# Two graph attention layers: the order of work between the layers, and where the low halves of v are made

**Profile.** One profiled execution on the slowest core, in us unless ns is written; L12 is line 12 of the kernel. 1 busy time (PEld: TensorE's weight loads), 2 busy tenths in 40 slices (PEclk: granted clock), 3 DMA queues, 4 the chain that ended last, 5 costly groups with the idle time before them and its releaser, 6 DMA issues.

```text
span 393.3 us, 14187 instructions; the slowest of 8 cores (389.9 to 393.3 us)
## 1 busy us (share of the span) xinstructions
PE 370.7 (94%) x6189; PEld 307.7 (78%) x6189; DVE 328.7 (84%) x689; ACT 292.9 (74%) x372; POOL 40.0 (10%) x59
## 2 busy tenths in 40 slices
PE   7898899999999999999999989899999989999991
PEld 7755656776678667776786678799999989999991
DVE  2389498688786996888888986899999999999985
ACT  2437666696678666987897896899999989896143
POOL 0130000010111010101110111001000000100022
PEclk9999999999999999999999999899999999999998
DMA  7957679689696696896996635136201510410014
GB/s 198 269 156 218 165 149 304 217 203 277 179 257 200 166 205 196 165 301 173 210 244 170 91 99 115 45 98 86 71 18 56 100 17 5 44 19 3 6 43 174
DMA packets 51719, 56.15 MB, mean 143 GB/s; under 512 B 35965, under 2 KB 41290, under 8 KB 51274
## 3 DMA queue, kind: packets, MB, share of 16 engines
q1 hardware_dynamic: 51082, 53.66, 52.2%
q0 software_dynamic: 576, 1.60, 4.1%
HBM read 43.12 MB, written 2.14 MB: 115 GB/s over the span
## 4 chain that ended last, share of the span: by engine, by line
PE 51%; DVE 22%; ACT 12%; issue 11%; DMA 2%; POOL 1%; POOLq 0%; DVEq 0%; ACTq 0%
PE e_ps L393 17%; ACT masks L1271 9%; PE out_ps L448 6%; PE out_ps L440 6%; PE out_ps L441 6%; DVE masks L1381 4%; DVE masks L1379 4%; PE pT_ps L426 3%; PE x_ps L469 3%; PE acc L1177 3%; PE pT_ps L353 2%; PE y_ps L376 2%; DMA v<-values 2%; DVE x_all L1500 1%; DVE values L1439 1%
## 5 line engine op out<-in xcount | busy, mean ns | idle before, releaser
L1177 PE MATMUL acc<-v,masks 128*128 128x65 f16 x4096 | 128.6, 193 | 2.0 <-DVE v L1445 1.2
L1177 PEld LDWEIGHTS acc<-v,masks 128*128 128x128 fp8e4 x4096 | 128.1, 97 | 2.5 <-DVE v L1445 1.3
L1271 ACT ACTIVATE masks<-probs,d_huge 128x2048 fp8e4<-128x2048 f32 (+1 forms) x58 | 98.7, 1786 | 1.4 <-PE acc L1177 1.4
L440 PE MATMUL out_ps<-h_hi,pT_hi 128*128 128x257 f16 x256 | 59.8, 274 | 0.9 <-ACT gat L602 0.9
L441 PE MATMUL out_ps<-h_lo,pT_hi 128*128 128x256 f16 x256 | 59.6, 273 | 0.0
L393 PE MATMUL e_ps<-xT_hi,y_hi 128*128 128x512 f16 x128 | 48.5, 379 | 2.7 <-DVE y_lo L716 1.8
L393 PE MATMUL e_ps<-xT_hi,y_lo 128*128 128x512 f16 x128 | 48.5, 379 | 0.0
L393 PE MATMUL e_ps<-xT_lo,y_hi 128*128 128x512 f16 x128 | 48.5, 379 | 0.0
L594 ACT ACTIVATE pT_hi<-pT_ps 128x512 f16<-128x512 f16 x64 | 38.0, 594 | 8.5 <-PE pT_ps L426 8.3
L753 DVE CUSTOM_DVE_ANT_0 probs<-e_ps,edge_bias 128x512 f32<-128x512 f32 x64 | 43.4, 681 | 0.2 <-PE e_ps L393 0.2
L1379 DVE SCALAR_TENSOR_TENSOR masks<-masks,adjT 128x1024 int32<-128x1024 int32 (+1 forms) x40 | 40.3, 1006 | 0.8 <-ACT masks L1271 0.6
(11 more groups left out here) (149 smaller groups left out, 543.6 us busy)
## 6 DMA issues: line engine op xcount, KB each, us to landing
adj_in<-adj SPq DMA_DIRECT2D x32, 512.0 KB, 5.1
adjT_in<-adj_turned SPq DMA_DIRECT2D x32, 512.0 KB, 5.6
probs<-s_rows SPq DMA_DIRECT2D x24, 128.0 KB, 2.9
probs<-xT SPq DMA_DIRECT2D x4, 512.0 KB, 11.3
x_all<-x SPq DMA_DIRECT2D x4, 512.0 KB, 7.4
out<-x_all SPq DMA_DIRECT2D x16, 128.0 KB, 1.8
v<-values POOLq DMA_DIRECT2D x12, 130.0 KB, 3.1
q<-w SPq DMA_DIRECT2D x2, 256.0 KB, 8.5
```

The source lines that it names most:

```text
L440: nc.tensor.matmul(out_ps[:, 0:C + 1], w_hi, h3_hi[:, j, :], start=(j == 0), stop=False)
L1177: ins = nc.tensor.matmul(into, weights, v[:, h % 2, l, j, m], start=(first and unit == m == l == 0), stop=True, skip_group_check=True)
L1271: nc.scalar.activation(mask_bytes[:, slot(NT * h + j), 0, cols, j % 2], s_row, ACT.Relu, bias=d_huge[:, h, j:j + 1], scale=HUGE, saturate= ...
```

**Old kernel.**

| of the profiled execution | |
|---|---|
| its own time | 395.14 us |
| span of the slowest core (core 0) | 393.3 us, other cores 389.9 to 392.6 |
| busy shares PE, DVE, ACT | 94%, 84%, 74% |
| chain that ended last | PE 51%, DVE 22%, ACT 12%, issue 11% |
| last P product of layer 0 starts | 240.65 us |
| 30 warm-up products of layer 1 | 251.38 us, taking 2.62 us |
| first mask products | 253.84 us |
| busy from 270 to 290 us (20.00) | PE 19.80, DVE 19.23, ACT 20.00 |
| busy from 290 to 330 us (40.00) | PE 38.37, DVE 39.17, ACT 38.85 |
| granted TensorE clock, 247.5 to 251.6 and 251.6 to 254 us | 0.76 and 0.71, 1.00 before and after |

**Computes.**

```python
# layer 0
h1, h2, h3 = x @ W1, x @ W2, x @ W3
e = leaky_relu(h1 @ h2.T, 0.2); e = where(adj > 0, e, NEG_INF)
x = layernorm(x + relu(softmax(e) @ h3))
# layer 1
q = (x @ W).reshape(N, 4, 64)
e = q @ a_src [:, None] + q @ a_dst [None, :]      # per head
e = where(e >= 0, e, 0.2 * e); e = where(adj > 0, e, NEG_INF)
x = layernorm(x + elu(softmax(e) @ q))
```

**Change tried.** Layer 0's q(14) goes behind the last P product, and ScalarE's and VectorE's work around it is reordered; the warm-up products are fewer, 30 in front of the first mask product are replaced by 12 and 6 further ahead; the spread of the s rows is cut into two DMAs, each behind a transposing DMA; v of heads 2 and 3 is weighed and split at earlier n.

```diff
             def spread_s(part, half):
...
-                sp.dma_start(into, s_first[first:last, :].rearrange("r n -> (r n)").partition_broadcast(P)
+                parts = slice(half * P // 2, (half + 1) * P // 2)
+                sp.dma_start(into[parts], s_first[first:last, :].rearrange("r n -> (r n)").partition_broadcast(P // 2)
...
-                if t == S_PART_AT[0]:
-                    spread_s(0)
...
                 turn_low(t + 1, 0)
+                if t == S_PART_AT[0]:
+                    spread_s(0, 0)
...
                 turn_low(t + 1, 1)
+                if t == S_PART_AT[0]:
+                    spread_s(0, 1)
...
                 make_pv_low(t, 0)
-                if not more:
-                    make_q(t - 1)
                 make_pv_low(t, 1)
-            keep_warm(58)
+            make_q(NT - 2)
+            keep_warm(46)
             turn_x1(NT - 1)
-            keep_warm(18)
+            keep_warm(14)
             make_q(NT - 1)
...                                                  # ScalarE
-            copy_q(NT - 2)
             near_steps(NT - 1, 1)
             relu(NT - 1)
+            copy_q(NT - 2)
             linked(2 * NT - 2)
+            linked(2 * NT - 1)
+            high_x1T(NT - 1)
             near_steps(NT - 1, 2)
-            high_x1T(NT - 1)
-            linked(2 * NT - 1)
             copy_q(NT - 1)
...                                                  # VectorE
             st.late_s(dve, 0)
-            st.late_s(dve, 1)
             invert(L)
-            st.ready_d(dve, *D_READY[NT])
             residual(L)
             moments(L)
             mean_variance(L)
             add_eps(L)
+            st.ready_d(dve, *D_READY[NT])
+            st.late_s(dve, 1)
             normalise(L)
+            turned_edges(L // 2)
             low_x1T(L)
             st.near_cut(dve, 5)
-            turned_edges(L // 2)
...                                                  # layer 1
-        WEIGHED_AT, LOW_AT = (3, 32, 47), (17, 40, 56)
+        WEIGHED_AT, LOW_AT = (3, 28, 44), (17, 36, 52)
...
+            keep_warm(12)
             pe.wait_ge(d_top_part, 1)
...
             nc.tensor.transpose(acc[0:H, 5, 0:P], d_top[:], ident[:]).then_inc(d_top_turned, 1)
+            keep_warm(6)
             pe.wait_ge(top_diagonal_full, 1)
...
-            keep_warm(30)
             sum_first()
```

More of the change, by code:

```diff
@@ L260, in store_s, with spread_s @@
                 sp.dma_start(s_first[first:last, :], st.s_rows[0:last - first, :]).then_inc(s_part_stored, 16)
-            def spread_s(part):
+            def spread_s(part, half):
                 first, last = S_PARTS[part]
@@ L301, in sync_program @@
             store_s(1)
-            spread_s(1)
+            for half in range(2):
+                spread_s(1, half)
             sp.wait_ge(edge_turned_full, 1)
@@ L1275, in near_step @@
             if j == 0:
-                act.wait_ge(st.s_part_loaded[0], 16)
+                act.wait_ge(st.s_part_loaded[0], 32)
             act.wait_ge(d_huge_full, 1 + sum(last <= j for last in d_ready))
@@ L1286, in far_step @@
                     act.wait_ge(s_head_full, 1)
-                    act.wait_ge(st.s_part_loaded[1], 16)
+                    act.wait_ge(st.s_part_loaded[1], 32)
                 step(act, 0, j, s_all[:, 0, far], far, far_step_full)
@@ L1408, in own_step @@
                     dve.wait_ge(s_head_full, 1)
-                    dve.wait_ge(st.s_part_loaded[1], 16)
+                    dve.wait_ge(st.s_part_loaded[1], 32)
                 else:
```

**After the run.** Run time went up by 1.3%.

The changed kernel takes 401.40 us (median of 4 runs, 399.69 to 409.27), against 395.37 us for the kernel before. The ratio is 1.013 with a 95% interval of 1.0088 to 1.0173. Ratios here leave out runs in which one die had a lower TensorE clock, as the one at 409.27 us. The profiled execution took 399.69 us; its slowest core is core 7 (core 0 before). By core the spans were 389.9 to 393.3 us before and are 394.4 to 397.7 us after; the medians of the dies went from 391.4 and 391.3 us to 396.2 and 396.8 us.

A forecast was written before the change was run, and what follows sets the result against it. Between the layers the way was to run through TensorE, VectorE's row work and the turn of x1(15). Terms -0.6 + 2.25 - 1.19 = +0.45 us, perhaps 0.2 us back from the clock, gave about 395.4 us, range 394.1 to 396.5.

The forecast's parts named there:

- three places: Between the layers, at tile 30 and at head 2's start: -0.6, +2.25 and -1.19 us, said to carry the sum.
- nothing else waits: Beyond the places summed, no engine was expected to wait; later masks were to keep some us of room.
- q(14) behind the last P product: Between the layers: turn of x1(15) from 245.15 to near 244.3 us, of which 0.6 us reach d_top.
- ScalarE's mask step of 1.15 us: Between the layers: this step was said to stand no longer before the last relu.
- The cut's wait: VectorE's cut of x1(15) follows ScalarE's tile 11 step: starts near 246.3 us, ends near 247.6 us.
- The feared delay by q(14)'s sum on GpSimd: Strongest slower case: the later sum holds back the last inverse deviation, the 0.6 us vanish, 396.1 us; slower overall 0.27.
- TensorE's earlier start: Layer 1: without 30 warm-up products (2.62 us), mask products start some 3 us earlier, spent waiting by tile 30.
- The earlier low v: At the start of head 2: removes TensorE's 1.19 us wait.
- the later tile 30: TensorE leaves tile 30 near 302.5 us, 1.65 us later; v's 2.32 us weighing now precedes VectorE's cut; +2.25 us in the sum.
- The clock between the layers: A TensorE clock that stays up between the layers may give 0.2 us back.

**Why the prediction was wrong.**

**The main cause.** The loss comes from one move that the prediction left out of its sum: the spread of the first s rows went behind P's transposing DMAs. With the new spread alone the kernel took 401.66 us against 395.41 us; with it alone undone, the changed kernel was back at 396.16 us; and with just the first spread, uncut, put behind the second transposing DMA it took 402.22 us against 396.25 us. Before, the spread was issued at 163.6 us (core 0), landed 5.8 us later at 169.4 us, and ScalarE first read it at 172.6 us: 3.2 us to spare, and 0.8 to 4.0 us over the eight cores. Afterwards (core 7) the second half was issued at 168.18 us, behind two transposing DMAs of which the first had waited 2.3 us for VectorE's low P, and landed 9.36 us later. ScalarE's program has a fixed order, so it stood 7.0 us at its first near mask step, with the copy of turned P behind that, and TensorE waited 5.4 us. Then TensorE ran at half clock. With the new spread in the kernel before, and that mask step moved behind the tile's exponentials, the kernel took 395.25 us against 396.25 us beside it.

**The step that failed** is the opening one, that three places, all between the layers or in layer 1, carry the sum, and with it that nothing else waits. The moved DMA was put at nothing without a look at when its first reader comes. The runs showed a wait of 4.0 to 7.7 us for it on all eight cores, and 6.7 us more (median) from GpSimd's inverse deviation of row tile 9 to that of row tile 10. The trace of before had the answer: on core 0 P's second transposing DMA was issued at 168.99 us, held its queue until 172.64 us, and the reader came at 172.6 us. A transfer issued behind it, and needing 5.8 us, had to be late. (The second half was in fact issued somewhat sooner, 1.0 to 1.7 us ahead of tile 9's deviation where this reading puts it 0.7 us behind: with the spread no longer ahead of it, the second transposing DMA held the queue only 1.2 to 1.9 us, for 2.6 to 4.6 us before.)

**q(14) behind the last P product.** Said: 0.85 us at the turn of x1(15), the last row tile of layer 0's output, of which 0.6 us reach d_top, VectorE's reduction that layer 1 starts from, as VectorE's cut would wait for ScalarE's step. Measured: the last inverse deviation and the turn come 1.0 us earlier (7.33 for 8.35 us from the deviation before to the turn), d_top 0.84 us. The cut's wait appeared, 0.69 us. Right in kind, 0.24 us too small. One reason given for it was not so: ScalarE's mask step of 1.15 us was said to stand no longer before the last relu. It still does, but with the copy of q(14) gone from in front of it, it is over 1.30 us before the relu can start. The feared delay by q(14)'s sum on GpSimd did not come, with little to spare: on core 7 the sum ended 0.09 us before the last inverse deviation started. The work between the layers changed alone measured 0.9993 of the kernel before (0.9964 to 1.0022), no clear change. In its trace about half of the 0.84 us was lost again, as d_top to the end took 145.6 us for 145.1 us (medians of the cores); where, is not shown.

**TensorE's earlier start, and VectorE's weighing of v ahead of the masks.** Said: without the 30 warm-up products TensorE's mask products start some 3 us earlier, but TensorE leaves tile 30, the last mask pair of head 1's near half, 2.25 us later, counted from d_top. Measured: the first mask products start 3.0 us behind d_top on all cores, for 4.1 to 5.7 us before, which with the 0.84 us at d_top makes them 1.9 to 3.5 us earlier, 3.5 us on the core of the rows. TensorE goes on at tile 30 after 52.6 us before and 54.85 us after. The wait is right, and the earlier start was indeed spent waiting: 0.45 us for the high half of head 0's v on all eight cores, 0.83 us for its low half on seven, the rest for masks.

**The earlier low v.** Said: the 1.19 us wait at the start of head 2 goes. It went on all seven cores that had it. But the sum took the later tile 30 and this wait for a net +1.06 us at the end, and from d_top to the end the kernels take 145.1 and 145.2 us. That term was mis-sized: it is about nothing. What failed is that a delay of TensorE was taken for a delay of the end. With the old spread, and the work between the layers changed in both, moving v to the earlier places put TensorE's last product from 136.7 to 138.1 us behind d_top (medians of the cores), but what follows that product to the end shrank from 9.0 to 7.3 us. A likely reason, argued and not tested, is that the end follows VectorE's total work, which moving an operation leaves alone; VectorE was busy 39.2 of the 40 us from 290 to 330 us before.

**The clock between the layers.** Said: staying up may give 0.2 us back. Before, the granted clock fell there on five of the eight cores, and the 30 warm-up products took 2.46 to 3.40 us on these and 1.84 us on the three others. After, it fell on one core of eight (core 5, 0.59 from 254 to 258 us), as it did on one core of eight in each of the two kernels with the old spread and the new work between the layers. So it did stay up on most cores, but a gain from it does not show, as d_top to the end took no less. What a lower clock costs showed elsewhere: on core 7 tile 9 to tile 10 grew by 7.1 us, 5.4 us by the wait and the other 1.7 us behind it, where the products of turned P came 0.21 us apart instead of 0.11 us.

The Trainium skill bears on this in three places. Its page "DMA: Bandwidth & Descriptors", section "Anatomy of one DMA — SWDGE (gpsimd) path", says that any semaphore wait happens on the issuing sequencer before dispatch. The trace agrees: here SyncE issues, and on core 7 neither half was issued while it waited 2.3 us for low P. The same page of the Trainium skill, "Rules for kernel authors", advises to issue a DMA early and wait on its semaphore late. The runs agree: issued 5 to 8 us later against tile 9's deviation, the halves cost 1.6%, and a reader standing 6.9 us later made that good. The same section of the Trainium skill says of two transfers to disjoint partition halves, "Don't bother". The runs agree: halves at the old place measured 1.0007 of the kernel before.

**What to carry to other kernels.**

A DMA that moves down an in-order queue moves behind every wait of that queue. Price it by three rows: when what stands ahead of it is issued, its time to landing, and when its first reader runs; then ask what the reader's engine does next, for that is what the delay hits. Here 0.8 to 4.0 us of spare time on a side product were overdrawn, and the price was paid by the main product. If a transfer has to go late, move its reader too.

**What the runs showed of the hardware.**

- After 5.4 us without work TensorE came back at half clock (1.2 GHz): 0.50 granted from 179.2 to 184.3 us on core 7. The clock fell on all eight cores of the changed kernel, whose waits there were 2.4 to 6.1 us. On core 0, idle for 2.4 us, the granted clock from 176 to 181 us was 0.66; on core 3, idle for 3.0 us, it was 0.51 over the 2.5 us behind the wait. The Trainium skill, "TensorE: Matmul & The Clock Gate", "What's actually happening", names 1.2 GHz as the clock of an idle array, and this trace agrees on the level; over the idle 5.3 us itself the granted clock still averaged 0.90.
- The transfer behind the transposing DMAs was not only issued later, it also took longer: 8.4 to 9.9 us uncut on eight cores, against 3.6 to 7.2 us at the old place (the changed kernel with the old spread). In the changed kernel the slower half took 6.3 to 10.0 us, 9.4 us on core 7. What slowed it, the transposition or the edge load beside it, was not separated.
- The old place was not free for SyncE's queue: it stood there 3.0 to 5.7 us for the store of the s rows, with P's transposing DMAs behind it, and the second of these then held the queue 2.6 to 4.6 us. In the changed kernel that stand is gone and the second held it 1.2 to 1.9 us. The time does not show a gain from this by itself.
- With the new place and a late enough reader, tile 9 to tile 10 took 13.66 us on all cores, and 13.90 us before. The ratio of that kernel, 0.9967, has an interval that ends at 0.9995. The mask step gone from in front of turned P's copy may be the 0.24 us; how it would make 1 us is not shown.
